# Mixture-of-experts rows in pairs of tiles, with the first weights as the stationary operand

## The chip, the cores and the metric

The kernel runs on one core of a Trainium2 chip. The metric is the device time of one execution in microseconds, as the median of several runs. Matrix products run on TensorE (PE; PEld is its weight load), elementwise work on VectorE (DVE), activations on ScalarE (ACT), and GpSimd (POOL) issues the indirect DMAs, that is gathers and scatters whose row numbers stand in a table. SyncE (SP) issues plain DMAs.

## What is computed

A block of a transformer over 2 x 1024 tokens of width 256: cross attention, and behind it a mixture of 8 experts of which every token takes 2.

```python
x = x + xattn(layernorm(x), ctx, ctx, Wq, bq, Wk, bk, Wv, bv, Wo, bo)   # 16 heads, 154 keys
xn = layernorm(x)
probs = softmax(xn @ router_w.T)            # 8 experts
vals, idx = top_k(probs, 2)
for e in range(8):
    w = sum(where(idx == e, vals, 0))
    h = gelu(xn @ w1[e].T)                  # 256 -> 1024
    out = out + w[:, None] * (h @ w2[e].T)  # 1024 -> 256
x = x + out
```

All is fp32. With the inputs given, the 4096 choices fall on the experts as 155, 473, 598, 1105, 160, 225, 467 and 913 rows.

## The kernel before, in words

The kernel is written by hand: every engine has its own program, and the engines meet at semaphores. An engine takes its instructions in the order in which they are written.

The attention part goes over 16 tiles of 128 tokens and stores two arrays in DRAM: `out` (the residual so far) and `rows` (the normalized tokens with the two router weights). Behind it VectorE makes tables from the router's choices: the rows are sorted by expert, and every expert's rows are filled up to a multiple of 128. A unit of 128 rows of one expert is a *slot*; there are at most 39 (`SLOTS`), and `t_used` says how many are used. `tok_i` holds the tokens of each slot, `t_pair` the expert of slots s and s+1, `t_split` which half of which expert's weights is to be prepared.

The expert part goes over the slots (`ff_slots`): slots 0 to 3 unrolled, 4 to 31 in a hardware loop of four slots, and from 32 on unrolled, each under an `If` that asks `t_used`. Loops use semaphore values from registers, unrolled slots constants.

Precision: a product of fp32 operands is made of three fp32r products, high x high, high x low and low x high, where the high part is the rounded operand and the low one the rest. So each operand needs two copies, made by one rounding copy and one subtraction.

One slot, engine by engine, in the order of each program:

- GpSimd, `slot` (line 434): gather the 128 rows of slot s+4 into one of four buffers (`gather`, line 422), after waiting until slot s's buffer is free; then wait for the output of slot s (`ys_made`) and for the preceding scatter to have landed (`added`), and scatter it with addition into `out` (line 445). From slot 32 on it also waits until its own scatter has landed. `wait_alone` is a wait with one more small instruction behind it where the value comes from a register.
- TensorE, `slot` (line 1205): transpose the gelu output of slot s (eight 128x128, line 1210); `row_transposes(s + 2)` (two, line 1164); `up(s + 1)`: 12 matmuls with the rows as the stationary operand and 512 columns of w1 streaming (line 1180), into one 128x1024 area of PSUM; `down(s)`: 24 matmuls with 256 columns (line 1193).
- ScalarE, `slot` (line 581): high part of the transposed gelu output (line 588), high part of the next expert's weights where `t_split` says so (line 562), gelu of slot s+1 (line 570).
- VectorE, `slot` (line 938): low part of the transposed gelu output (944), `take_rows(s + 2)` (919 to 932: high and low part of the transposed rows, the token numbers for the next gather, the row weights), low part of weights (868), output of slot s times its row weight (959).
- SyncE: loads of 2 MB (line 318), w1 and w2 of one expert together, each after the split of the expert before. Split weights of two experts fit on the core, chosen by the parity of the expert.

What is early or late in a program thus decides about the transfers too: the gather of slot s+4 stands behind the scatter of slot s-1.

## Time and profile before

| | |
|---|---|
| median of 3 runs | 510.18 us (509.72 to 511.18) |
| profiled execution, its own time | 508.37 us |
| its span, first to last instruction | 506.6 us |
| mean granted TensorE clock | 0.951 |
| TensorE, VectorE, ScalarE, GpSimd busy | 88%, 66%, 45%, 50% of the span |
| chain that ended last | TensorE 72%, VectorE 8%, DMA 5%, GpSimd 5%, issue 4% |
| attention part | up to about 208 us |
| tables, first gathers | about 208 to 238 us |
| expert part | about 238 us to the end |

A row of the profile names an engine, a line of the kernel, an operation and "output<-input". Times in the timeline are us from the start of the span, and the square brackets give the idle time of the engine before the instruction and what ended it ("issue" means that no wait shows). A granted clock of 1.00 is TensorE's 2.4 GHz, and 0.50 is 1.2 GHz. `big` is one large SBUF tensor of which raw weights, gathered rows, gelu output and slot output are parts; `KB` holds the split weights. Busy time is an average; what bounds a part is read from the chain of waits and from what an engine waited for.

### The profile page before, as it was taken

The page shows a single profiled execution, that of the slowest core. Times are in us where ns is not written, and L with a number is a line of the kernel's source. Part 1 is how long each engine was busy: PE and PEld are TensorE (multiplying, and loading weights), DVE is VectorE, ACT ScalarE, POOL GpSimd, SP SyncE. Part 2 cuts the span into 40 slices and gives each one's busy share as a digit, 9 for nine tenths or more (in the row PEclk, how much of TensorE's full clock was granted, in tenths as well). Part 3 has the DMA queues.
Part 4 walks back from the last instruction along what each step waited for, and adds up shares of the span by engine and source line. Part 5 has one row for each costly group of instructions (what it writes and reads, how often), then busy time and mean ns, then how long its engine had stood idle before and what let it go on. Part 6 is the DMA issues. An engine that isn't in the chain of part 4 may idle for free.

```text
span 506.6 us, 12153 instructions
## 1 busy us (share of the span) xinstructions
PE 447.3 (88%) x3485; PEld 390.4 (77%) x3486; DVE 335.3 (66%) x791; ACT 228.2 (45%) x387; POOL 255.5 (50%) x302
## 2 busy tenths in 40 slices
PE   5877999999999998217689999999999999999980
PEld 2576888888888885213579999999999889999970
DVE  1977999999999996597367474574336667333440
ACT  1165767767666675040445263442335544333220
POOL 3698878787787776105026344443333336333431
PEclk9799999999999999657989999999999999999986
DMA  8301112111112110501453526244222562222220
GB/s 239 132 26 43 58 60 85 52 54 60 55 59 83 52 64 33 186 3 52 167 186 64 189 44 197 46 113 121 41 42 42 190 204 43 40 42 42 38 40 10
DMA packets 23067, 41.72 MB, mean 82 GB/s; under 512 B 5792, under 2 KB 18720, under 8 KB 22016
## 3 DMA queue, kind: packets, MB, share of 16 engines
q1 hardware_dynamic: 12512, 28.67, 15.9%
q0 software_dynamic: 7056, 9.88, 11.5%
q10 hardware_dynamic: 3472, 2.83, 1.8%
q8 instruction: 15, 0.25, 0.2%
q14 instruction: 12, 0.10, 0.1%
HBM read 25.88 MB, written 9.19 MB: 69 GB/s over the span
## 4 chain that ended last, share of the span: by engine, by line
PE 72%; DVE 8%; DMA 5%; POOL 5%; issue 4%; ACT 2%; ACTq 1%; DVEq 0%; POOLq 0%; SPq 0%
PE ps_s L1193 18%; PE ps_s L1180 17%; PE ps_s L1031 10%; PE ps_t L1210 6%; PE ps_t L1046 6%; DMA big<-in_wexp 3%; PE ps_a L1064 3%; PE ps_c L1081 3%; POOL KB L250 2%; PE ps_a L997 2%; PE ps_a L1059 2%; PE ps_c L1164 2%; DMA xs<-in_x 2%; ACT KB L562 1%; PE ps_c L1093 1%
## 5 line engine op out<-in xcount | busy, mean ns | idle before, releaser
L445 POOL DMA_INDIRECT result<-big,rowtok x36 | 57.1, 1586 | 147.2 <-DVE big L959 74.9
L1193 PEld LDWEIGHTS ps_s<-KB,hidT 128*128 128x128 f32 x864 | 108.1, 190 | 5.8 <-issue 2.9
L1180 PE MATMUL ps_s<-KB,xgT 128*128 (+1 forms) x432 | 111.9, 409 | 0.6 <-issue 0.6
L1193 PE MATMUL ps_s<-KB,hidT 128*128 x864 | 109.4, 282 | 2.1 <-issue 2.1
L1180 PEld LDWEIGHTS ps_s<-KB,xgT 128*128 128x128 f32 x432 | 80.4, 193 | 17.6 <-issue 0.8
L588 ACT ACTIVATE hidT<-ps_t 128x512 fp32r<-128x512 f32 x72 | 39.1, 595 | 91.0 <-PE ps_t L1210 91.0
L1031 PE MATMUL ps_s<-KB 128*128 (+1 forms) x384 | 71.8, 323 | 8.9 <-POOL KB L349 5.5
L944 DVE TENSOR_TENSOR hidT<-ps_t,hidT 128x512 fp32r<-128x512 f32 x72 | 46.4, 686 | 35.2 <-ACT hidT L588 35.2
L570 ACT ACTIVATE big<-ps_s 128x1024 f32<-128x1024 f32 x36 | 36.9, 1024 | 69.7 <-PE ps_s L1180 68.8
L1031 PEld LDWEIGHTS ps_s<-KB 128*128 128x128 f32 x384 | 56.9, 193 | 13.2 <-issue 5.4
L959 DVE TENSOR_SCALAR big<-ps_s,wrow 128x256 f32<-128x256 f32 x36 | 17.4, 482 | 72.8 <-PE ps_s L1193 72.6
L422 POOL DMA_INDIRECT big<-rows,gtok x39 | 44.9, 1150 | 40.6 <-DVE gtok L877 22.9
L510 ACT ACTIVATE PT<-ps_t 128x512 f32<-128x512 f32 x80 | 47.5, 599 | 21.1 <-PE ps_t L1046 19.3
L360 POOL TENSOR_TENSOR half<-big 128x256 f32<-128x256 f32 x64 | 47.4, 741 | 15.2 <-ACT big L502 14.9
L702 DVE TENSOR_TENSOR big<-ps_s,mx 128x616 f32<-128x616 f32 x64 | 50.2, 785 | 1.2
L693 DVE TENSOR_REDUCE mx<-ps_s 128x4 f32<-128x616 f32 x64 | 50.4, 788 | 0.4 <-PE ps_s L1031 0.3
L868 DVE TENSOR_TENSOR KB<-big,KB 128x2048 f32 (+1 forms) x16 | 36.4, 2290 | 12.4 <-ACT KB L562 7.2
L1210 PE MATMUL ps_t<-id_sb,big 128*128 128x128 f32 x288 | 38.3, 277 | 6.7 <-ACT big L570 6.6
L502 ACT ACTIVATE big<-big 128x512 f32<-128x512 f32 x64 | 39.8, 625 | 1.0 <-DVE big L702 1.0
L1210 PEld LDWEIGHTS ps_t<-id_sb,big 128*128 128x128 f32 x288 | 32.8, 143 | 7.8 <-ACT big L570 7.5
L1046 PE MATMUL ps_t<-id_sb,big 128*128 128x128 f32 x256 | 38.2, 274 | 0.0
L562 ACT ACTIVATE KB<-big 128x2048 f32 (+1 forms) x16 | 30.2, 1912 | 8.7 <-DMA big<-in_wexp 8.7
(153 smaller groups left out, 596.5 us busy)
## 6 DMA issues: line engine op xcount, KB each, us to landing
big<-in_wexp SPq DMA_DIRECT2D x8, 2048.0 KB, 7.8
V_cur<-V_all SPq DMA_DIRECT2D x16, 384.0 KB, 2.6
result<-x SPq DMA_DIRECT2D x16, 128.0 KB, 1.7
rows<-xn SPq DMA_DIRECT2D x16, 128.0 KB, 2.1
xs<-in_x ACTq DMA_DIRECT2D x1, 1536.0 KB, 12.9
big<-rows,gtok POOLq DMA_INDIRECT x39, 2.8
result<-big,rowtok POOLq DMA_INDIRECT x36
xs<-in_x ACTq DMA_DIRECT2D x2, 256.0 KB, 5.8
```

The costliest lines, as they stand in the source:

```text
L360: pool.tensor_tensor(half[:, :, :], pm[u][:, heads, 0:64], pm[u][:, heads, 64:128], ALU.add).then_inc(half_made, 1)
L422: pool.indirect_dma_start(XG[:, u, :], None, rows, bass.IndirectOffsetOnAxis(gtok[:, u:u + 1], 0)).then_inc(xg_loaded[u], 16)
L445: pool.indirect_dma_start(out, bass.IndirectOffsetOnAxis(rowtok[:, u:u + 1], 0), ys[:, u % 2, :], None, compute_op=ALU.add).then_inc(added ...
L510: act.activation(PT[:, k, :, :], ps_t[(5 * u + k) % 2][:, :].rearrange("p (a n) -> p a n", a=4), ACT.Copy).then_inc(t_made, 1)
L693: dve.tensor_reduce(m, src, AX.X, ALU.max).then_inc(mx_made, 1)
L702: dve.tensor_tensor(dst, src, m.unsqueeze(3).to_broadcast([P, 2, 2, KEYS]), ALU.subtract).then_inc(diff_made, 1)
L944: dve.tensor_tensor(hidT[:, 1, 4 * a:4 * a + 4, :], ps_t[a][:, :].rearrange("p (a n) -> p a n", a=4), hidT[:, 0, 4 * a:4 * a + 4, :].bitca ...
L1031: last = mm(ps_s[q % 2][:, j, 0:2 * KEYS].rearrange("p (h k) -> p h k", h=2), a[:, u, g, :], rhs, start=k == 0, stop=k == 2)
L1046: last = pe.transpose(ps_t[(5 * u + k) % 2][:, j * P:(j + 1) * P], src, id_sb[:, :])
L1180: last = mm(ps_s[0][:, c, :], xgT[:, u % 2, a, k, :], w1[:, bass.ds(par, 1), w, k, 512 * c:512 * (c + 1)].squeeze(1), start=k == 0 and n = ...
L1193: last = mm(ps_s[1][:, u % 2, 0:D], hidT[:, a, j, :], w2[:, bass.ds(par, 1), w, j, :].squeeze(1), start=j == 0 and n == 0, stop=j == HJ - ...
L1210: last = pe.transpose(ps_t[j // 4][:, (j % 4) * P:(j % 4 + 1) * P], hid[:, j * P:(j + 1) * P], id_sb[:, :])
```

## The change

The expert part works on *pairs*: 256 rows of one expert, at most 23 (`PAIRS`), each with two halves of 128 rows. Pairs 0 to 3 are unrolled, 4 to 15 are the loop, and the rest stand under nested `If`s.

- `up`: a 128x128 block of w1 is the stationary operand and the 256 rows stream past. Its output has the hidden units on the partitions, so the transposes of the gelu output are gone. It is made in four parts of one PSUM bank each.
- gelu of each part goes to SBUF, and VectorE makes both its high and its low part (`turn`).
- `down`: the high part of the hidden rows is multiplied with high w2 and low w2 side by side in one matmul of 512 columns, and the low part with high w2. The half that belongs to low w2 lies in its own columns; ScalarE scales it by the row weight (`scale_low`) and VectorE adds it to the other.
- w1 has one split copy instead of two, w2 has two. The loads of w1 and w2 are separate, 1 MB each.
- Four row buffers are now two pairs' worth: GpSimd gathers for pair s+2 in iteration s, and TensorE transposes these rows in iteration s, between `up(s + 1)` and `down(s)`.
- The tables are in units of 256, `t_split` is made with them in front, and some large tables lie over the array of the input tokens.

```diff
-SLOTS = (2 * TOK + E * (P - 1)) // P
+PAIR = 2 * P
+PAIRS = (2 * TOK + E * (PAIR - 1)) // PAIR
+SLOTS = 2 * PAIRS
...
-WB = KC * HID + HJ * D
+W1, W2 = KC * HID, HJ * D
+WB = W1 + W2
...
+        xgT = sb("xgT", [P, 2, 2, KC, PAIR], f32r)
+        hid = big[:, o5:o5 + HID * 2].rearrange("p (b n) -> p b n", b=4)
+        y_low = big[:, o6 + 4 * D:o6 + 6 * D].rearrange("p (h d) -> p h d", h=2)
...
+        PARTS1 = [slice(k * HID + h * (HID // 2), k * HID + (h + 1) * (HID // 2)) for h in range(2) for k in range(KC)]
...
+        FF_LOOP = 2 * TOK // PAIR
...
+                pair(s, s, 0, lambda d: True)
+                    pair(4 * i + u, u, i, lambda d: True)
+            def remaining(s):
+                    pair(s, s % 4, s // 4, lambda d: s + d < PAIRS)
+                    if s + 1 < PAIRS:
+                        remaining(s + 1)
...
+            remaining(FF_LOOP)
...
                     for u in range(2):
-                        sp.wait_ge(xg_loaded[u], 16)
+                        sp.wait_ge(xg_loaded[u], 32)
                 if e:
-                    sp.wait_ge(w_lo, HALVES * e)
-                sp.dma_start(wraw, wexp[e]).then_inc(w_loaded, 16)
+                    sp.wait_ge(w1_lo, NP1 * e)
+                sp.dma_start(wraw1, wexp[e, :, 0:W1]).then_inc(w1_loaded, 16)
+                if e:
+                    sp.wait_ge(w2_lo, e)
+                sp.dma_start(wraw2, wexp[e, :, W1:WB]).then_inc(w2_loaded, 16)
...
         def _(pool):
...
             def gather(u):
-                pool.indirect_dma_start(XG[:, u, :], None, rows,
-                                        bass.IndirectOffsetOnAxis(gtok[:, u:u + 1], 0)).then_inc(xg_loaded[u], 16)
+                for h in range(2):
+                    n = 2 * (u % 2) + h
+                    pool.indirect_dma_start(XG[:, n, :], None, rows,
+                                            bass.IndirectOffsetOnAxis(gtok[:, n:n + 1], 0)).then_inc(xg_loaded[u % 2], 16)
...
             for u in range(2):
...
-            for u in range(4):
+            for u in range(2):
                 gather(u)
             for u in range(2):
...
-            def slot(s, u, i, has):
-                if has(4):
+            def pair(s, u, i, has):
+                if has(2):
...
                     wait_alone(gtok_made, s + 2)
                     wait_alone(xgT_made, s + 1)
                     wait_alone(wrow_made, s + 1)
                     gather(u)
...
-                wait_alone(ys_made, s + 1)
-                if not isinstance(s, int) or s >= 1:
-                    wait_alone(added, 16 * s)
-                pool.indirect_dma_start(out, bass.IndirectOffsetOnAxis(rowtok[:, u:u + 1], 0),
-                                        ys[:, u % 2, :], None, compute_op=ALU.add).then_inc(added, 16)
+                for h in range(2):
+                    wait_alone(ys_made, 2 * s + h + 1)
+                    if h or not isinstance(s, int) or s >= 1:
+                        wait_alone(added, 32 * s + 16 * h)
+                    pool.indirect_dma_start(out, bass.IndirectOffsetOnAxis(rowtok[:, u, h:h + 1], 0),
+                                            ys[:, 2 * (u % 2) + h, :], None, compute_op=ALU.add).then_inc(added, 16)
                 if isinstance(s, int) and s >= FF_LOOP:
-                    pool.wait_ge(added, 16 * (s + 1))
+                    pool.wait_ge(added, 32 * (s + 1))
...
         def _(act):
...
+            def split_w1(e):
+                act.wait_ge(w1_loaded, 16 * e + 16)
+                for cols in PARTS1:
+                    act.activation(ws1[:, 0, cols], wraw1[:, cols], ACT.Copy).then_inc(w1_hi, 1)
+            def split_w2(e, par):
+                act.wait_ge(w2_loaded, 16 * e + 16)
+                dst = ws2[:, par, 0, :] if isinstance(par, int) else ws2[:, bass.ds(par, 1), 0, :].squeeze(1)
+                act.activation(dst, wraw2, ACT.Copy).then_inc(w2_hi, 1)
+            split_w1(0)
+                for b in range(4):
+                    act.wait_ge(up_psum, 4 * s + b + 1)
+                    if not isinstance(s, int) or s >= 1:
...
+                    act.activation(hid[:, b, :], ps_s[b // 2][:, b % 2, :], ACT.Gelu).then_inc(hid_made, 1)
+            def scale_low(s, u, h):
+                act.wait_ge(down_psum, 2 * s + h + 1)
...
+                    act.wait_ge(ys_made, 2 * s + h - 1)
+                act.activation(y_low[:, h, :], ps_t[h][:, D:2 * D], ACT.Copy,
+                               scale=wrow[:, u, h, 3:4]).then_inc(low_made, 1)
+            split_w2(0, 0)
...
+            with act.If(to_split > 0):
+                split_w1(to_split % E)
+            def pair(s, u, i, has):
...
+                    with act.If(to_split >= E):
+                        e = to_split // E
+                        split_w2(e, e % 2)
+                    with act.If(to_split % E > 0):
+                        split_w1(to_split % E)
+                for h in range(2):
+                    scale_low(s, u, h)
...
+            split_w1(0)
...
+                n = 2 * (u % 2)
...
+                    dve.wait_ge(added, 32 * (s - 3))
...
+            def turn(s, u):
+                if not isinstance(s, int) or s >= 2:
+                    dve.wait_ge(down_psum, 2 * (s - 1))
+                for b in range(4):
...
+                    dve.wait_ge(hid_made, 4 * s + b + 1)
+                    dve.tensor_copy(hidT[u % 2][:, 0, js, :], src).then_inc(hidT_hi, 1)
+                    dve.wait_ge(hidT_hi, 4 * s + b + 1)
+                    dve.tensor_tensor(hidT[u % 2][:, 1, js, :], src, hidT[u % 2][:, 0, js, :].bitcast(fp32),
+                                      ALU.subtract).then_inc(hidT_lo, 1)
+            split_w2(0, 0)
...
+            turn(0, 0)
+            with dve.If(to_split > 0):
+                split_w1(to_split % E)
+            def pair(s, u, i, has):
...
+                    with dve.If(to_split >= E):
+                        e = to_split // E
+                        split_w2(e, e % 2)
+                    with if_used(dve, s + 1):
+                        turn(s + 1, (u + 1) % 4)
+                    with dve.If(to_split % E > 0):
+                        split_w1(to_split % E)
+                    take_rows(s + 2, (u + 2) % 4, has(4))
+                for h in range(2):
+                    dve.wait_ge(low_made, 2 * s + h + 1)
+                    if not isinstance(s, int) or s >= 2:
+                        dve.wait_ge(added, 32 * (s - 2) + 16 * (h + 1))
+                    dve.scalar_tensor_tensor(ys[:, 2 * (u % 2) + h, :], ps_t[h][:, 0:D], wrow[:, u, h, 3:4],
+                                             y_low[:, h, :], ALU.mult, ALU.add).then_inc(ys_made, 1)
...
             def row_transposes(s, u):
+                pe.wait_ge(xg_loaded[u % 2], 32 * (s // 2) + 32)
                 if not isinstance(s, int) or s >= 1:
                     pe.wait_ge(xgT_made, s)
+                for h in range(2):
+                    for c in range(KC):
+                        last = pe.transpose(ps_c[:, c * PAIR + h * P:c * PAIR + (h + 1) * P],
+                                            XG[:, 2 * (u % 2) + h, c * P:(c + 1) * P], id_sb[:, :])
                 last.then_inc(xgT_psum, 1)
...
+            PARTS = ((0, 0), (1, 0), (0, 1))
             def up(s, u, e):
                 pe.wait_ge(xgT_made, s + 1)
+                for j in range(HJ):
+                    if j % 4 == 0:
+                        pe.wait_ge(w1_lo, NP1 * e + 2 * (j // 4) + 2)
+                    if j % 2 == 0 and (not isinstance(s, int) or s >= 1):
+                        pe.wait_ge(hid_made, 4 * s + j // 2 - 3)
                     for k in range(KC):
                         for n, (a, w) in enumerate(PARTS):
+                            last = mm(ps_s[j // 4][:, j // 2 % 2, (j % 2) * PAIR:(j % 2 + 1) * PAIR],
+                                      w1[:, w, k, j * P:(j + 1) * P], xgT[:, u % 2, a, k, :],
...
+                    if j % 2:
+                        last.then_inc(up_psum, 1)
             def down(s, u, e):
...
+                pe.wait_ge(w2_lo, e + 1)
+                for h in range(2):
+                    if not isinstance(s, int) or s >= 1:
+                        pe.wait_ge(ys_made, 2 * s + h - 1)
+                    half_rows = slice(h * P, (h + 1) * P)
+                    for j in range(HJ):
+                        if h == 0 and j % 2 == 0:
+                            pe.wait_ge(hidT_lo, 4 * s + j // 2 + 1)
+                        mm(ps_t[h][:, :].rearrange("p (w d) -> p w d", w=2), hidT[u % 2][:, 0, j, half_rows],
+                           w2[:, bass.ds(par, 1), :, j, :].squeeze(1), start=j == 0, stop=j == HJ - 1,
+                           skip_group_check=True)
+                        last = mm(ps_t[h][:, 0:D], hidT[u % 2][:, 1, j, half_rows],
...
+                                  skip_group_check=True)
+                    last.then_inc(down_psum, 1)
...
             row_transposes(0, 0)
...
             up(0, 0, 0)
+            row_transposes(1, 1)
+            def pair(s, u, i, has):
...
                 if has(1):
                     with if_used(pe, s + 1):
                         up(s + 1, (u + 1) % 4, e1)
+                if has(2):
+                    row_transposes(s + 2, (u + 2) % 4)
                 down(s, u, e0)
...
```

## Rows read from the trace of the kernel before

**Rows 1.** The page: busy time, share of the span and instructions of each engine

```profile
PE 447.3 (88%) x3485; PEld 390.4 (77%) x3486; DVE 335.3 (66%) x791; ACT 228.2 (45%) x387; POOL 255.5 (50%) x302
```

**Rows 2.** Stretches: us, busy time of each engine, granted clock, DMA share, GB/s

```profile
320.00:360.00 40.00, 40.00 (x276) 36.85 (x275) 21.13 (x57) 16.28 (x20) 15.10 (x13) 1.00 0.38 92
```

**Rows 3.** Chain of waits in order of time, one slot of it: start, us, what

```profile
454.37 0.22 PE ps_c L1164 x2
454.59 2.81 PE ps_s L1180 x12
457.40 2.84 PE ps_s L1193 x24
460.23 0.88 PE ps_t L1210 x8
```

**Rows 4.** Groups by line and shape: busy, mean ns | idle before, releaser

```profile
L445 POOL DMA_INDIRECT result<-big,rowtok x36 | 57.1, 1586 | 147.2 <-DVE big L959 74.9 <-issue 41.5 <-DMA result<-big,rowtok 25.9
...
L944 DVE TENSOR_TENSOR hidT<-ps_t,hidT 128x512 fp32r<-128x512 f32 x72 | 46.4, 686 | 35.2 <-ACT hidT L588 35.2
...
L868 DVE TENSOR_TENSOR KB<-big,KB 128x2048 f32 x14 | 31.8, 2291 | 12.4 <-ACT KB L562 7.2 <-issue 5.1
...
L476 ACT ACTIVATE xnT<-ps_a 128x256 f32<-128x256 f32 x16 | 6.1, 379 | 9.0 <-PE ps_a L990 9.0
...
L660 DVE TENSOR_TENSOR KB<-big,KB 128x616 fp32r<-128x616 f32 x1 | 0.8, 801 | 0.0
...
L658 DVE CAST KB<-big 128x616 fp32r<-128x616 f32 x1 | 0.5, 480 | 0.0
```

**Rows 5.** Timeline inside the loop, VectorE and GpSimd: start, us, what [idle before]

```profile
330.66 0.48 DVE L959 TENSOR_SCALAR big<-ps_s,wrow 128x256 f32<-128x256 f32 x1
...
332.16 1.59 POOL L445 DMA_INDIRECT result<-big,rowtok  x1 [3.84 <-issue]
...
334.05 0.99 POOL L422 DMA_INDIRECT big<-rows,gtok  x1 [0.30 <-DVE gtok L921]
```

**Rows 6.** Timeline of the last slots, which are unrolled

```profile
474.47 1.59 POOL L445 DMA_INDIRECT result<-big,rowtok  x1 [3.10 <-DVE big L959]
...
479.34 0.99 POOL L422 DMA_INDIRECT big<-rows,gtok  x1 [3.28 <-issue]
...
490.31 4.63 PE L1193 MATMUL ps_s<-KB,hidT 128*128 x24 [2.09 <-issue]
...
494.98 0.48 DVE L959 TENSOR_SCALAR big<-ps_s,wrow 128x256 f32<-128x256 f32 x1 [3.97 <-PE ps_s L1193]
495.74 1.56 POOL L445 DMA_INDIRECT result<-big,rowtok  x1 [6.23 <-DVE big L959]
```

**Rows 7.** Line 422, the gather: from its issue to landing, all 39

```profile
DMA to landing us min/median/max: 2.7/2.8/6.2
```

**Rows 8.** Timeline after TensorE's long idle time near the start of the slots

```profile
254.85 1.84 PE L1210 MATMUL ps_t<-id_sb,big 128*128 128x128 f32 x8 [4.36 <-ACT big L570]
```

**Rows 9.** Stretches of 2 us after that idle time

```profile
256.00:258.00 2.00, 2.00 (x9) 1.81 (x8) 1.94 (x4) 1.08 (x2) 0.42 (x1) 0.50 0.27 49
...
260.00:262.00 2.00, 2.00 (x17) 1.92 (x16) 0.00 (x0) 1.03 (x1) 0.50 (x1) 1.00 1.03 442
```

**Rows 10.** Timeline: a gather beside a subtraction from SBUF to SBUF

```profile
267.80 2.29 DVE L868 TENSOR_TENSOR KB<-big,KB 128x2048 f32 x1 [0.52 <-issue]
268.11 2.85 POOL L422 DMA_INDIRECT big<-rows,gtok  x1 [0.30 <-issue]
```

**Rows 11.** Timeline: a weight load and the scatter that waited

```profile
303.96 0.33 SPq L318 DMA_DIRECT2D big<-in_wexp  x1
...
313.20 1.59 POOL L445 DMA_INDIRECT result<-big,rowtok  x1 [4.99 <-DMA result<-big,rowtok]
```

**Rows 12.** Timeline of the start: a table, and the first up product

```profile
219.31 1.46 DVE L842 TENSOR_TENSOR at_slot<-count_sb,slot_f 128x1248 f16<-128x1248 f32 x1
...
237.85 4.59 PE L1180 MATMUL ps_s<-KB,xgT 128*128 128x512 f32 x12 [0.57 <-issue]
```

More of the change, by code:

```diff
@@ L602, in _ @@
+            ff_pairs(act, pair)
         @block.vector
@@ L966, in _ @@
+            ff_pairs(dve, pair)
         @block.tensor
@@ L1185, in down @@
             def down(s, u, e):
                 par = e % 2
-                pe.wait_ge(w_lo, HALVES * e + HALVES)
-                pe.wait_ge(hidT_lo, 2 * s + 2)
-                if not isinstance(s, int) or s >= 2:
-                    pe.wait_ge(ys_made, s - 1)
-                for j in range(HJ):
-                    for n, (a, w) in enumerate(PARTS):
-                        last = mm(ps_s[1][:, u % 2, 0:D], hidT[:, a, j, :],
-                                  w2[:, bass.ds(par, 1), w, j, :].squeeze(1),
-                                  start=j == 0 and n == 0, stop=j == HJ - 1 and n == 2)
@@ L1203, in _ @@
             up(0, 0, 0)
-            def slot(s, u, i, has):
-                pair = pe.value_load(table(t_pair, s), min_val=0, max_val=E * E - 1)
-                e0, e1 = pair % E, pair // E
-                pe.wait_ge(hid_made, s + 1)
-                for j in range(HJ):
-                    last = pe.transpose(ps_t[j // 4][:, (j % 4) * P:(j % 4 + 1) * P], hid[:, j * P:(j + 1) * P],
-                                        id_sb[:, :])
-                last.then_inc(hidT_psum, 1)
-                if has(2):
-                    row_transposes(s + 2, (u + 2) % 4)
+            row_transposes(1, 1)
+            def pair(s, u, i, has):
+                both = pe.value_load(table(t_pair, s), min_val=0, max_val=E * E - 1)
+                e0, e1 = both % E, both // E
                 if has(1):
```

246 lines of the change are left out of this document (86 added, 160 removed).

## The prediction, made before the change was run

> **What bounds the kernel now.** I read the page first: the span is 506.6 us and TensorE is 88% busy [rows 1]. The engine table by stretches then says where: in the expert part a window of 40 us is full of TensorE work at a granted clock of 1.00, while VectorE has 21 and GpSimd 15 us of it [rows 2]. The diff touches only the tables behind the attention (from 219 us) and the expert part, so everything ahead of 219 us stays. The chain of waits over the expert part is TensorE alone, slot after slot [rows 3]: row transposes 0.22, up 2.81, down 2.84, hidden transposes 0.88, and 6.72 us from one slot to the next. There are 36 slots (36 scatters [rows 4]), so 242 us. GpSimd is not in that chain: its gather runs four slots ahead.
>
> **What the change does to TensorE.** The counts 155, 473, 598, 1105, 160, 225, 467, 913 need 2+4+5+9+2+2+4+8 = 36 slots of 128 now and 1+2+3+5+1+1+2+4 = 19 pairs of 256 afterwards. TensorE's work for a pair: up is 8 x 2 x 3 = 48 matmuls of 256 columns. The down product has that shape today, 24 of them in 2.84 on the chain, and I take 0.123 each with the hand-over between products, hence 5.9 us (two slots of up cost 5.6 today). Down is 16 matmuls of 512 columns (2.81 / 12 = 0.23) and 16 of 256 (0.123): 5.6 us, where two slots cost 5.7. Row transposes are four, 0.43. The 16 hidden transposes, 1.76 us, are gone [rows 3]. Sum 11.9 us against 13.44: TensorE's own work falls by 1.5 us a pair. Every matmul still has its own weight load in the trace (3485 and 3486 [rows 1]), also the successive ones that share a stationary block today, so I count no loads away.
>
> **What VectorE and ScalarE take on.** The gelu output lands in SBUF and VectorE makes both halves: four times a copy (128x616 in 0.48, so 0.41 for 512) and a subtraction (0.80, so 0.67): with waits 4.6 us. take_rows is twice as wide (2 x 0.69 by the 128x512 row, and 0.6 of small ones): 2.0. Two outputs 1.0. A pair that brings a new expert adds 2.3 for w2 and 4 x 0.62 for w1 [rows 4]. Together 7.6, or 12.4 with an expert. Were TensorE the bound, the six later changes of expert would each stick out some 1.3 us; in the forecast below they are hidden by its cycle of 18 us. ScalarE, scaled from 0.38 us for 256 columns [rows 4], has 4 x 0.6 for gelu, 2 x 0.38 for the low parts and some 4 for an expert's weights: 7 at most, beside the rest.
>
> **What is moved: the gather.** This is the step that decides. Today GpSimd at slot s gathers for slot s+4, and TensorE transposes those rows two slots later. After the change GpSimd at pair s gathers for pair s+2, into the two buffers just freed, and TensorE transposes these rows within its own iteration s, ahead of down(s). And GpSimd comes to this gather only after it has issued the second scatter of pair s-1, which waits until the first scatter has landed. So there is now a loop: first half of down(s-1), its output, scatter, landing, second scatter, two gathers, landing, transposes, first half of down(s). Its price, step by step, from the end of the first half of down:
> - output: ScalarE scales the low part (128x256 from PSUM, 0.38), VectorE joins (0.48), with hand-overs 1.0 [rows 4, 5];
> - to the scatter's start: in the loop 1.0 (330.66 + 0.48 = 331.14, scatter at 332.16); in unrolled slots 0.3 (494.98 + 0.48 to 495.74) [rows 5, 6];
> - until it has landed and the next starts: slots from 32 on wait for their own scatter before the next gather, and 474.47 to 479.34 is 4.87, of which the scatter's issue is 1.59 [rows 6]; the next step here is a scatter, not a gather, and I take 4.8, between 3.5 and 5.5;
> - second scatter 1.59, gap 0.3, first gather 0.99, gap 0.3: 3.2 [rows 5];
> - second gather to landing 2.8 [rows 7], and 0.3 to TensorE;
> - row transposes 0.4, first half of down 2.8.
> Sum 16.3 us at full clock in the loop, 15.6 unrolled, against 11.9 of TensorE work: TensorE idles 4.4 us before each set of row transposes.
>
> **What the idle time costs besides.** After 4.36 us of idle the eight hidden transposes at 254.85 took 1.84, where others take 0.88 to 1.04 [rows 3, 8], and in the window from 256 to 258 us the granted clock was 0.50, the 1.2 GHz level [rows 9]. After 2.09 us of idle the 24 matmuls at 490.31 took 4.63 instead of 2.84 [rows 3, 6], 1.8 us more. The restart lies inside my loop, so I add 1.6 (bounds 0 and 2.5, for how the fall lies to the restart): 17.9. The Trainium skill, TensorE: Matmul & The Clock Gate, section HAM oscillation, says that a kernel which waits for a DMA between groups of matmuls can start every group throttled; the rows agree. At full clock throughout, the pair would take 16.3.
>
> A gather also waits for VectorE: at 268.11 it took 2.85 instead of 0.99 and ended 0.87 after the 2.29 us subtraction from SBUF to SBUF that began at 267.80 [rows 10]. VectorE now has eight such operations of 0.4 to 0.7 us in each pair. A wait can't gain; bounds 0 and 1.5, taken 0.3 since their bulk falls before the gathers: 18.2 in the loop and 17.5 unrolled. The Trainium skill, SBUF — State Buffer, section SBUF: two separate sides (its "DVE blocks DMA" trap), names the same stall for copies from SBUF to SBUF.
>
> Weight loads: the scatter of 305.34, issued with a 2 MB load of 303.96 in flight, let the next start only at 313.20, 9.2 us after the load's issue [rows 11]. Loads are now 1 MB; less 1 MB at the 442 GB/s seen in [rows 9], 2.4 us, that is some 6.9 us (an estimate). Twelve come after the first two pairs. Those of w2 start about 5 us into an iteration and could hold the gathers from 10.0 to 11.9; those of w1 start after the gathers. A load in flight can't hasten them; bounds 0 and 3 us each, taken 0.6 as the mean of both kinds: 7 us.
>
> **The start.** at_slot and coded grow from 39 to 46 columns (+0.25 each on 1.46 [rows 12]); the split tables cost four small operations in front of the token list (+0.8) and the others shrink (-0.3): 1.0 us later. The second gather must be in before the first row transposes, take_rows is wider, but w1's shorter operations hold the first gather up less than 2.3 us: up(0) starts at 238.3 where it did at 237.85 [rows 12]. It takes 5.9 + 1.5 of low clock: 245.7. The rows of pair 1 are transposed only then (246.1), VectorE takes them (248.1), splits w2 (250.4), turns the four parts (255.0), and splits the first half of w1 for expert 1, since there is one copy of it (256.3). up(1) with a cold start 7.6, transposes 0.4, first half of down(0) 2.8: 267.
>
> **Sum.** 267 + 4 unrolled cycles x 17.5 + 12 loop cycles x 18.2 = 555.4. From pair 16 on GpSimd also waits for its second scatter to land before it gathers (+3.0 by 4.87 against 1.59 + 0.3 [rows 6]), and these gathers, of pairs that don't exist, still hold TensorE: 2 x 20.5 = 41, so 596.4. Then output 1.0, 0.3, 4.8 and the last scatter 1.6: 604.1. From the last scatter's end to the span's end it is 506.6 - 495.74 - 1.56 = 9.3 [rows 6]: 613.4. Loads 7: 620. The profiled execution took 508.37 for its 506.6; its own time after would be 622. The median of the runs shown is 1.8 over the profiled one, so 622 to 624; I say 622.
>
> **Rivals.**
> 1. TensorE stays the bound, as the change intends. For it: 11.9 us of work against 13.44. It needs the gathers landed 5.9 us after the end of down, and by the loop above the second scatter starts 1.0 + 1.0 + 4.8 - 2.8 = 4.0 after it, so the rows are there at 4.0 + 3.2 + 2.8 = 10.0, or at 8.0 if it waits for nothing but its own output (1.0 + 1.0). Time: up(1) from 256, then 7.6 + 17 x 11.9 + 2 x 6 and six experts x 1.3 = 485, tail 15: 500, so 502. This is faster than before. It decides if rows arrive within 5.9 us of the iteration's start. Chance 0.07.
> 2. The loop is as told but the clock stays at 1.00, or the first scatter lands so early that the second waits only for its own output (then 2.0 us less a pair). Either takes 29 to 37 us off: 585 to 593. For it: 4.8 is read from a wait that ended in a gather. Against: the clock fell after 4.4 and after 2.1 us of idle. Chance 0.23.
> 3. Loads, locks and VectorE add up: with an expert's change VectorE's 12.4 us come in front of the output. If each change costs 5 us and each pair 1 us more, 650. Chance 0.08.
> 4. Near no change (505 to 515): the gathers are late by less than 2 us on average. Chance 0.02.
> The forecast itself, 600 to 640, has 0.60.
>
> **Numbers.** Predicted 622. The range takes the forecast, rival 2 and part of rival 3: 574 to 648. About 0.3% is what a measurement of this kernel can tell from no change; faster by more 0.06, within 0.02, slower 0.92.
>
> **What would show it.** Right: TensorE idle 3 to 5 us in every pair, released by the gather's landing before the row transposes; 16 to 19 us from pair to pair; GpSimd's first and second scatters of a pair 4.8 apart with the DMA as releaser; granted clock near 0.85 in the expert part; 38 scatters. Wrong: row transposes that start right behind up, a VectorE chain that releases them instead, or scatters that lie 3 us apart.

## The result, and the profile after

The changed kernel takes 633.44 us (median, 631.0 to 634.25) against 509.95 for the kernel before on the same chip: a ratio of 1.2415, 95% interval 1.2387 to 1.2444. The forecast was 622, range 574 to 648, slower. The profiled execution took 631.0 us, for which the 622 was made, with a span of 629.0 us and a mean granted clock of 0.867.

The page of the changed kernel: busy time and the chain that ended last.

```profile
PE 463.2 (74%) x3429; PEld 406.4 (65%) x3430; DVE 368.5 (59%) x788; ACT 217.3 (35%) x417; POOL 271.0 (43%) x307
...
PE 42%; DMA 23%; issue 13%; POOL 9%; DVE 8%; ACT 2%; POOLq 1%; ACTq 0%; DVEq 0%
```

No engine is nearly full any more; against [rows 1] TensorE's share fell from 88% to 74%. Its busy time even rose, from 447.3 to 463.2 us, since matmuls at the 1.2 GHz level are longer: the kernel of e1 below has the same 3429 matmuls in 425.0 us of busy time, at a mean granted clock of 0.941. DMA landings, 5% of the chain before, are 23%.

Three of the waits of the changed kernel from 236 us on: engine and line, what it waited for, us in total, times, longest. Line 1192 is the row transposes, 468 the scatter.

```profile
...
PEld ps_c L1192 <- DMA big<-rows,gtok: 110.0, 19, 12.4
PE ps_c L1192 <- DMA big<-rows,gtok: 105.8, 19, 12.1
...
POOL result L468 <- DMA result<-big,rowtok: 54.4, 18, 3.5
```

TensorE waits for gathered rows 19 times, 105.8 us in all; GpSimd waits 18 times for the first scatter of a pair to land. In the kernel before no TensorE matmul waited for a gather after 236 us, and GpSimd waited for a scatter 5 times, 25.9 us in all [rows 4], off the chain. One quiet pair (no new expert) in the chain of waits, in order of time; the lines left out are the rest of the first half of down and pieces under 0.6 us:

```profile
397.15 3.79 DMA result<-big,rowtok
...
401.76 0.07 POOL result L468
...
402.15 1.13 issue
...
403.65 1.13 POOL big L444
404.78 0.30 issue
405.08 2.77 DMA big<-rows,gtok
407.85 0.04 issue
407.90 1.12 PE ps_c L1192 x4
409.01 0.43 PE ps_t L1226
...
412.75 0.48 ACT big L606
...
413.37 0.49 DVE big L990
...
414.88 3.91 DMA result<-big,rowtok
```

This is the loop that the prediction had set out: first scatter (397.15), its landing, second scatter (401.76, and its issue with the 1.13 behind it), two gathers (403.65, 405.08), landing, row transposes (407.90), half of down, ScalarE's scaling, VectorE's sum, next first scatter (414.88): 17.7 us. Line 444 is the gather, 1226 down, 606 the scaling and 990 the sum. In the place of [rows 3], where one TensorE product follows the other, TensorE has 4.7 of the 17.7 us.

The timeline of the same stretch shows the idle time of TensorE in brackets:

```profile
407.90 1.12 PE L1192 MATMUL ps_c<-id_sb,big 128*128 128x128 f32 x4 [4.50 <-DMA big<-rows,gtok]
```

and the engine table by 2 us (us, busy time and count of PE, PEld, DVE, ACT, POOL, then granted clock, DMA share, GB/s) shows the clock behind it, and behind the next such wait:

```profile
408.00:410.00 2.00, 2.00 (x8) 1.81 (x9) 0.95 (x3) 0.00 (x0) 0.00 (x0) 0.50 0.00 0
410.00:412.00 2.00, 2.00 (x11) 1.73 (x10) 0.73 (x4) 0.00 (x0) 0.00 (x0) 0.83 0.00 0
426.00:428.00 2.00, 1.89 (x7) 1.80 (x8) 0.74 (x3) 0.00 (x0) 0.00 (x0) 0.50 0.88 225
428.00:430.00 2.00, 2.00 (x7) 1.63 (x6) 0.95 (x5) 0.00 (x0) 0.00 (x0) 0.50 0.71 299
430.00:432.00 2.00, 2.00 (x10) 1.74 (x9) 0.00 (x0) 0.00 (x1) 0.00 (x0) 0.71 0.00 0
```

After the first wait (4.5 us) the clock is back at 1.00 within some 3 us, after the second (5.1 us) after some 5. How long the clock stays low, one case of which is in [rows 9], thus varies from pair to pair.

### The profile page after: what moved, and what is told of

Same layout as the page of the kernel before. It is cut to its first block, busy times and chain, and to the rows that moved or that the text cites. A ratio compares the mean times of both kernels' runs of the same rounds, so it can differ in the third digit from the quotient of the medians.

```text
span 629.0 us, 11042 instructions
## 1 busy us (share of the span) xinstructions
PE 463.2 (74%) x3429; PEld 406.4 (65%) x3430; DVE 368.5 (59%) x788; ACT 217.3 (35%) x417; POOL 271.0 (43%) x307
## 4 chain that ended last, share of the span: by engine, by line
PE 42%; DMA 23%; issue 13%; POOL 9%; DVE 8%; ACT 2%; POOLq 1%; ACTq 0%; DVEq 0%
DMA result<-big,rowtok 13%; DMA big<-rows,gtok 9%; PE ps_t L1226 8%; PE ps_s L1059 8%; PE ps_t L1074 5%; PE ps_t L1229 4%; POOL big L444 3%; PE ps_c L1192 3%; PE ps_s L1209 2%; PE ps_a L1092 2%; PE ps_c L1109 2%; POOL KB L267 2%; PE ps_a L1025 2%; PE ps_a L1087 2%; DVE big L990 1%
## 5 line engine op out<-in xcount | busy, mean ns | idle before, releaser
L1209 PE MATMUL ps_s<-xgT,KB 128*128 128x256 f32 x912 | 113.4, 285 | 10.9 <-DVE KB L905 9.4
L1209 PEld LDWEIGHTS ps_s<-xgT,KB 128*128 128x128 f32 x912 | 111.5, 193 | 12.1 <-DVE KB L905 9.7
L1192 PE MATMUL ps_c<-id_sb,big 128*128 128x128 f32 x84 | 21.1, 399 | 105.8 <-DMA big<-rows,gtok 105.8
L606 ACT ACTIVATE big<-ps_t,wrow 128x256 f32<-128x256 f32 x38 | 18.0, 474 | 223.4 <-PE ps_t L1229 223.4
L990 DVE SCALAR_TENSOR_TENSOR big<-ps_t,wrow,big 128x256 f32<-128x256 f32 x38 | 18.4, 484 | 100.4 <-ACT big L606 100.4
L1226 PE MATMUL ps_t<-KB,HTb 128*128 x160 | 71.3, 474 | 0.0
L598 ACT ACTIVATE big<-ps_s 128x512 f32<-128x512 f32 x76 | 44.6, 595 | 73.0 <-PE ps_s L1209 72.9
L1226 PE MATMUL ps_t<-KB 128*128 x144 | 64.0, 475 | 0.0
L937 DVE CAST xgT<-ps_c 128x512 fp32r<-128x512 f32 x21 | 14.5, 691 | 74.2 <-PE ps_c L1192 74.2
L533 ACT ACTIVATE PT<-ps_t 128x512 f32<-128x512 f32 x80 | 47.5, 599 | 20.6 <-PE ps_t L1074 18.7
L1229 PE MATMUL ps_t<-KB,HTb 128*128 x160 | 51.1, 320 | 0.0
L1229 PE MATMUL ps_t<-KB 128*128 x144 | 45.6, 317 | 0.0
L1226 PEld LDWEIGHTS ps_t<-KB,HTb 128*128 128x128 f32 x160 | 37.8, 236 | 8.9
```

Of the source, the lines that this page charges most:

```text
L533: act.activation(PT[:, k, :, :], ps_t[(5 * u + k) % 2][:, :].rearrange("p (a n) -> p a n", a=4), ACT.Copy).then_inc(t_made, 1)
L598: act.activation(hid[:, b, :], ps_s[b // 2][:, b % 2, :], ACT.Gelu).then_inc(hid_made, 1)
L1192: last = pe.transpose(ps_c[:, c * PAIR + h * P:c * PAIR + (h + 1) * P], XG[:, 2 * (u % 2) + h, c * P:(c + 1) * P], id_sb[:, :])
L1209: last = mm(ps_s[j // 4][:, j // 2 % 2, (j % 2) * PAIR:(j % 2 + 1) * PAIR], w1[:, w, k, j * P:(j + 1) * P], xgT[:, u % 2, a, k, :], start= ...
L1226: mm(ps_t[h][:, :].rearrange("p (w d) -> p w d", w=2), hidT[u % 2][:, 0, j, half_rows], w2[:, bass.ds(par, 1), :, j, :].squeeze(1), start= ...
L1229: last = mm(ps_t[h][:, 0:D], hidT[u % 2][:, 1, j, half_rows], w2[:, bass.ds(par, 1), 0, j, :].squeeze(1), start=False, stop=j == HJ - 1, s ...
```

## The experiments

My theory: the pair is bound by the loop through the late gather, and 1.6 us of it is the fall of TensorE's clock. Rivals: the layout of 256 rows with VectorE's new work costs the time; the clock or the weight loads do it alone. In the diffs "-" is the changed kernel unless said otherwise.

**Gather one pair earlier (e1).** The move alone undone, everything else of the change kept:

```diff
+            pool.wait_ge(gtok_made, 2)
+            pool.wait_ge(xgT_made, 1)
+            pool.wait_ge(wrow_made, 1)
+            gather(2)
             def pair(s, u, i, has):
-                if has(2):
-                    wait_alone(gtok_made, s + 2)
-                    wait_alone(xgT_made, s + 1)
-                    wait_alone(wrow_made, s + 1)
-                    gather(u)
+                if has(3):
+                    wait_alone(gtok_made, s + 3)
+                    wait_alone(xgT_made, s + 2)
+                    wait_alone(wrow_made, s + 2)
+                    gather(u + 1)
```

> The changed kernel with one edit: GpSimd gathers for pair s+3 instead of s+2 in its iteration s, so the rows are asked for one pair earlier and the loop down - scatter - landing - second scatter - gather - row transposes - down is cut. Nothing is left out. Theory (the loop over the late gather is the bound): TensorE's 11.9 us a pair bound the kernel again, with some 1.3 us for each change of expert: 495 to 515 us, and TensorE waits for no gather after the start. Rival (TensorE's clock, VectorE's new work or the weight loads bound the pair by themselves): 590 us or more.

Measured: 499.55 us, ratio to the kernel before 0.981 (0.9788 to 0.9832). So 134 us of the 633 hang on the place of the gather, and without that the change is 1.9% faster than before. Engine table of this kernel in the stretch from 300 to 340 us (columns as above):

```profile
300.00:340.00 40.00, 40.00 (x284) 37.38 (x284) 27.64 (x61) 14.76 (x25) 19.86 (x16) 1.00 0.46 103
```

TensorE is full at clock 1.00, as in [rows 2]. It needs no further buffer: the rows of pair s+1 have been taken by the time GpSimd comes to its iteration s.

**The kernel before, with only the late gather (e5).** The same move put into the kernel before ("-" is that kernel):

```diff
-            for u in range(4):
+            for u in range(2):
                 gather(u)
...
-                if has(4):
-                    wait_alone(gtok_made, s + 2)
+                if has(2):
+                    wait_alone(gtok_made, max(s, 1) if isinstance(s, int) else s + 0)
                     wait_alone(xgT_made, s + 1)
                     wait_alone(wrow_made, s + 1)
-                    gather(u)
+                    gather((u + 2) % 4)
```

> The kernel before with only the move of the gather: GpSimd gathers for slot s+2 instead of s+4 in its iteration s. Nothing is left out, slots of 128 rows stay. Theory (the move alone costs the time, not the pairs): from the end of down 0.5 output, 1.0 to the scatter, 1.6 + 0.3, 2.8 to the gather's landing, 0.3; then row transposes, up and down at a clock that has fallen, 5.9 + 1.8: 14.1 us a slot instead of 6.7, some 750 us (720 to 780). Rival (the pairs' layout and VectorE's work cost it): 505 to 520.

Measured: 778.59 us (ratio 1.5288, 1.5203 to 1.5373), inside the 720 to 780. Timeline of that kernel, GpSimd and TensorE:

```profile
502.87 0.99 POOL L422 DMA_INDIRECT big<-rows,gtok  x1 [0.30 <-issue]
505.75 0.69 PE L1164 MATMUL ps_c<-id_sb,big 128*128 128x128 f32 x2 [5.43 <-DMA big<-rows,gtok]
506.13 4.23 PE L1180 MATMUL ps_s<-KB,xgT 128*128 x12
...
514.72 1.59 POOL L445 DMA_INDIRECT result<-big,rowtok  x1 [10.86 <-issue]
516.61 0.99 POOL L422 DMA_INDIRECT big<-rows,gtok  x1 [0.30 <-issue]
519.49 0.69 PE L1164 MATMUL ps_c<-id_sb,big 128*128 128x128 f32 x2 [5.44 <-DMA big<-rows,gtok]
```

13.74 us from one slot's gather to the next. In the kernel before it is 6.72, from this gather to the one at 334.05 in [rows 5]:

```profile
327.33 0.99 POOL L422 DMA_INDIRECT big<-rows,gtok  x1 [0.30 <-issue]
```

The up product takes 4.2 us at the low clock where [rows 3] has 2.8. With slots of 128 rows the loop is paid 36 times, with pairs 19 times: the pairs soften the late gather, they don't cause the loss. e1 and e5 together refute the rival that the layout costs the time.

**One scatter for each pair (e2).** The first half's scatter is gone:

```diff
-                for h in range(2):
+                for h in (1,):
                     wait_alone(ys_made, 2 * s + h + 1)
-                    if h or not isinstance(s, int) or s >= 1:
-                        wait_alone(added, 32 * s + 16 * h)
+                    if not isinstance(s, int) or s >= 1:
+                        wait_alone(added, 16 * s)
```

> The changed kernel without the scatter of each pair's first half (left out: half of the output rows are never added). The second scatter then waits for its own output instead of the landing of the first. Theory: it starts 4.8 us after the first half of down instead of 6.8, so every pair is 2.0 us shorter, and the last two unrolled ones as well: 18 x 2.0 = 36 us less than the changed kernel's 633, that is 590 to 602. Rival (the first scatter's landing is not in the loop, the gathers themselves or VectorE are late): within 5 us of 633.

Measured: 581.65 us, 52 less than the changed kernel instead of 36, and below the 590 to 602. The landing of the first scatter is in the loop, the rival falls. What I had missed is that the shorter wait also saves clock: the mean granted clock is 0.899 instead of 0.867. Timeline of this kernel, one quiet pair, GpSimd and TensorE:

```profile
365.71 1.62 POOL L468 DMA_INDIRECT result<-big,rowtok  x1 [10.21 <-issue]
367.64 0.99 POOL L444 DMA_INDIRECT big<-rows,gtok  x1 [0.30 <-issue]
368.93 0.95 POOL L444 DMA_INDIRECT big<-rows,gtok  x1 [0.30 <-issue]
...
371.79 0.66 PE L1192 MATMUL ps_c<-id_sb,big 128*128 128x128 f32 x4 [2.51 <-DMA big<-rows,gtok]
```

The engine table of this kernel over that pair (columns as above; the granted clock is the number behind the five engines):

```profile
364.00:380.00 16.00, 13.49 (x100) 12.53 (x99) 7.63 (x17) 3.91 (x8) 3.56 (x3) 1.00 0.14 25
```

The next scatter follows at 380.13, 14.4 us after 365.71: that is my sum at full clock, 16.3, less 2.0. After an idle time of 2.5 us the clock stayed at 1.00 here. In the very next pair of this kernel, after 2.44 us, it did not, and that pair took 15.9 us:

```profile
380.00:395.00 15.00, 12.56 (x78) 11.37 (x77) 7.11 (x16) 2.95 (x6) 3.55 (x3) 0.89 0.14 26
```

After 2.09 us it had fallen too, in the kernel before behind the idle time of [rows 6]:

```profile
492.00:494.00 2.00, 2.00 (x11) 2.00 (x11) 0.00 (x0) 0.00 (x0) 0.00 (x0) 0.51 0.05 12
```

So an idle time of that length can go either way. The saving is uneven as well. In the loop the seven quiet pairs take 14.7 us on average instead of 18.7, but the five in which w2 of a new expert is split take 19.7 instead of 20.6: the first gather of these takes 2.4 to 2.8 us instead of 1.0, and the rows come late all the same.

**TensorE kept busy while it waits (e3).**

```diff
-                pe.wait_ge(xg_loaded[u % 2], 32 * (s // 2) + 32)
                 if not isinstance(s, int) or s >= 1:
                     pe.wait_ge(xgT_made, s)
+                if not isinstance(s, int) or s >= 2:
+                    for _ in range(20):
+                        mm(ps_c[:, :].rearrange("p (a n) -> p a n", a=4), ones_bf[:, :],
+                           ones_bf[:, :].unsqueeze(1).to_broadcast([P, 4, P]), start=True, stop=True)
+                pe.wait_ge(xg_loaded[u % 2], 32 * (s // 2) + 32)
```

> The changed kernel with 20 matmuls of 512 columns of ones (about 4.3 us at full clock), written to a PSUM area that the row transposes overwrite, in front of the wait for the gathered rows of each pair from the third on. TensorE's idle time is filled, the wait for the rows stays. Theory (of the loop's time 1.6 us is the fall of the clock after the idle time): the granted clock stays at 1.00, the loop is 1.6 us shorter, 18 x 1.6 = 29 us: 600 to 610. Rival (the low clock lies in time that is waited anyway): 630 to 636.

Measured: 609.34 us, 24 less and inside the 600 to 610, at a mean granted clock of 0.938. Timeline of this kernel:

```profile
381.47 4.49 PE L1191 MATMUL ps_c<-ones_bf 128*128 128x512 bf16 x20
...
383.92 0.99 POOL L444 DMA_INDIRECT big<-rows,gtok  x1 [0.30 <-issue]
386.70 0.66 PE L1196 MATMUL ps_c<-id_sb,big 128*128 128x128 f32 x4 [0.73 <-DMA big<-rows,gtok]
...
392.48 1.62 POOL L468 DMA_INDIRECT result<-big,rowtok  x1 [7.57 <-issue]
```

The rows are still late, but the transposes take 0.66 instead of 1.12 us, and from them to the next scatter it is 5.8 us instead of 7.0 in the changed kernel's pair above. So filling the waits gives back 24 of the 633 us with the gathers as late as they are. It doesn't fill all of them: in pairs with a new expert TensorE still idles up to 2.8 us behind the filler. In quiet pairs of the loop, at a granted clock of 1.00, the way from the transposes to the next scatter is 5.7 to 5.8 us.

**What holds up the second scatter and the gathers (e4, e6, e7, e10).** Over the twelve loop pairs the timelines of GpSimd and TensorE, of one profiled execution each, give these means in us. The columns after the first are the legs of the loop: issue of the second scatter, its end to the second gather's start, from there to the row transposes, from these to the next first scatter.

| kernel | first to second scatter | its issue | to the second gather | to the transposes | to the next scatter | pair |
|---|---|---|---|---|---|---|
| forecast | 4.8 | 1.6 | 1.6 | 3.1 | 6.8 | 18.2 with 0.3 for locks |
| changed | 4.67 | 2.34 | 1.80 | 3.06 | 7.60 | 19.46 |
| e4, hidden rows from PSUM | 4.74 | 2.14 | 1.63 | 3.14 | 7.61 | 19.26 |
| e6, w2 in four pieces | 4.80 | 1.89 | 1.77 | 3.44 | 7.61 | 19.50 |
| e7, small loads | 4.80 | 2.29 | 1.78 | 2.87 | 7.70 | 19.44 |
| e10, e6 and e7 | 4.67 | 2.01 | 1.79 | 2.85 | 7.60 | 18.93 |

The profiled executions are not all typical of their kernel: 631.0 us is the lowest of the changed kernel's four, 635.1 the highest of e6's five (629.9 to 635.1); e4, e7 and e10 had 629.3, 629.0 and 624.1. Differences of two or three us in the totals below can't be told from that spread. e9 and e10 were timed on another chip than e4 and e6 to e8; the kernel before took 510.7 us there and 509.8 here.

The second scatter's issue is 0.7 us longer on average than the first one's, 1.62. Timeline of the changed kernel's VectorE in a pair that brings a new expert (the split of w2):

```profile
437.95 2.29 DVE L913 TENSOR_TENSOR KB<-big,KB 128x2048 f32 x1 [2.13 <-ACT KB L590]
```

and of its GpSimd in the same stretch:

```profile
438.69 3.05 POOL L468 DMA_INDIRECT result<-big,rowtok  x1 [2.97 <-DMA result<-big,rowtok]
```

The scatter (3.05 us) lies over VectorE's subtraction from SBUF to SBUF (2.29 us), as the gather did in [rows 10]. e4 lets the copy and the subtraction for the hidden rows read the up product from PSUM, before gelu; the subtraction's other source, the high part, stays in SBUF:

```diff
-                    src = hid[:, b, :].rearrange("p (j n) -> p j n", j=2)
+                    src = ps_s[b // 2][:, b % 2, :].rearrange("p (j n) -> p j n", j=2)
...
-                        pe.wait_ge(hid_made, 4 * s + j // 2 - 3)
+                        pe.wait_ge(hidT_lo, 4 * s + j // 2 - 3)
```

> The changed kernel, but VectorE takes both parts of the hidden rows from PSUM (the raw up product) instead of from the gelu output in SBUF (left out: what gelu does to the hidden rows; ScalarE still computes it, and nobody uses it). Same number of operations, the copy 0.69 instead of 0.43 us, none with an SBUF source only. Theory (GpSimd's scatters and gathers are held up while VectorE works from SBUF to SBUF): the second scatter and the two gathers take 1.6, 1.0 and 1.0 us again in pairs without a new expert, some 0.5 us a pair: 620 to 628. Rival (the longer issues have another cause, or the lock costs nothing on the loop): 630 to 638.

Measured: 630.17 us, just at the edge of the rival's range: the total doesn't tell them apart, since 3 us is little more than its spread. The timeline does. The quiet pairs' second scatter is 1.58 in e4 where the changed kernel has up to 2.06, and the stretch to the second gather is 1.62 instead of 1.74 to 1.85. So the hold-up is real, worth 0.1 to 0.6 us in a quiet pair. Whether the copies or the subtractions cause it, e4 doesn't separate.

e6 cuts the long subtraction:

```diff
-                dve.tensor_tensor(lo, wraw2, hi.bitcast(fp32), ALU.subtract).then_inc(w2_lo, 1)
+                for n in range(4):
+                    c = slice(n * W2 // 4, (n + 1) * W2 // 4)
+                    last = dve.tensor_tensor(lo[:, c], wraw2[:, c], hi[:, c].bitcast(fp32), ALU.subtract)
+                last.then_inc(w2_lo, 1)
```

> The changed kernel with VectorE's subtraction for the low part of w2 in four pieces of 512 columns instead of one of 2048. Nothing is left out. Theory (in pairs that bring a new expert the second scatter waits for the end of this 2.29 us subtraction from SBUF to SBUF): the scatters of 2.9 to 3.3 us become about 2, some 1.2 us less in five to seven pairs: 6 to 9 us less, 624 to 628. Rival (the weight load in flight is what makes these pairs 2 us longer): 631 to 635.

Measured: 630.27 us (ratio 1.2371, 1.2336 to 1.2406), 3 less: outside the 624 to 628, and just below the rival's 631 to 635. The scatter's issue fell as said, 3.0 to 2.0 in those pairs, but in four of the pairs with a new expert the landing of the second gather rose from 3.4 to 3.7 us to 4.2 to 5.8: the gathers that start sooner fall into the load of w2. Timeline of SyncE and TensorE in such a pair of the changed kernel:

```profile
440.27 0.33 SPq L338 DMA_DIRECT2D big<-in_wexp  x1
447.30 1.12 PE L1192 MATMUL ps_c<-id_sb,big 128*128 128x128 f32 x4 [6.99 <-DMA big<-rows,gtok]
```

and in the same pair of e6:

```profile
446.44 0.33 SPq L338 DMA_DIRECT2D big<-in_wexp  x1
453.25 1.12 PE L1195 MATMUL ps_c<-id_sb,big 128*128 128x128 f32 x4 [6.98 <-DMA big<-rows,gtok]
```

In these four pairs the transposes start 6.7 to 7.0 us after the load's issue in the changed kernel and 6.4 to 7.3 us after it in e6. The load is issued when the subtraction is done (here at 440.24), and cutting the subtraction doesn't move that. In the profiled execution the pair is no shorter for it.

e7 takes the traffic away:

```diff
-                sp.dma_start(wraw1, wexp[e, :, 0:W1]).then_inc(w1_loaded, 16)
+                n = W1 // 16 if e else W1
+                sp.dma_start(wraw1[:, 0:n], wexp[e, :, 0:n]).then_inc(w1_loaded, 16)
...
-                sp.dma_start(wraw2, wexp[e, :, W1:WB]).then_inc(w2_loaded, 16)
+                sp.dma_start(wraw2[:, 0:n], wexp[e, :, W1:W1 + n]).then_inc(w2_loaded, 16)
```

> The changed kernel, with the weight loads after expert 0's cut to 128 of 2048 columns each (left out: most of the weights of experts 1 to 7; the splits run as before on what is there). Theory as forecast (loads in flight cost 7 us in all, by holding up landings): 624 to 628. If the loads explain all that the pairs with a new expert take over the quiet ones (16 us in the loop): 613 to 620. Rival (the loads fly beside the loop, the lock costs it all): 631 to 635.

Measured: 628.73 us, 4.7 less by the medians, 2.0 by the profiled executions, where I had put in 7 for the loads: just outside the 624 to 628, and far from 613 to 620. The way to the transposes falls to 2.87 us on average, and to 2.9 in the four pairs where it was 3.4 to 3.7; the scatters of 3 us stay, and the pair of the loop is as long as before: what one leg gives, the others take back.

> The changed kernel with both edits that gave little alone (630.3 and 628.7 us): the subtraction for w2 in four pieces, and weight loads after expert 0's cut to 128 columns (left out: most of the weights of experts 1 to 7). Theory (in pairs with a new expert the second scatter is held by the subtraction, and where it is not, the gathers are held by the load that is then in flight, so each hides the other): the pairs with a new expert lose 1.3 us of scatter and keep the gathers' 2.9 us to landing: 619 to 625, more than the 3.1 and 4.7 us of the two alone added up or about that. Rival (TensorE's clock takes back what the loop wins): 627 to 630.

Measured: 623.44 us (ratio 1.2204, 1.2172 to 1.2235), inside the 619 to 625 and 10.0 less than the changed kernel, where the two alone give 3.2 + 4.7 = 7.9; by the profiled executions it is 6.9, of which the twelve loop pairs give 12 x 0.53 = 6.4. Each alone left the pair where it was. The gain sits where the theory puts it: the five loop pairs in which w2 is split take 20.6 us on average in the changed kernel, 20.4 in e6, 20.3 in e7 and 19.4 in e10, the seven quiet ones 18.7, 18.9, 18.9 and 18.6. So a scatter that gets through sooner sends its gathers into the load that follows the same subtraction, and gains once that load is small. This rests on one profiled execution of each; the sums of the medians alone don't prove it.

**A better version (e8, e9).** On top of e1:

```diff
             row_transposes(0, 0)
+            row_transposes(1, 1)
             pe.wait_ge(pairs_made, 1)
             read_used(pe)
             up(0, 0, 0)
-            row_transposes(1, 1)
```

> The kernel with the gather one pair earlier (499.6 us), and TensorE transposes the rows of pair 1 ahead of the first up product instead of behind it, so that VectorE takes these rows and splits w2 of expert 0 while TensorE works. Nothing is left out. Theory (TensorE's 9.4 us of idle time before the second up product is VectorE's queue behind the late transposes): it shrinks by take_rows 2.0, w2 2.3 and part of the turning of the first pair, 4 to 6.5 us less, for 0.5 more in front: 493 to 496. Rival (w1 of expert 1 is what is late, by its load or its copy on ScalarE): 499 to 500.

Measured: 495.97 us (ratio 0.9732, 0.9691 to 0.9773), 3.6 less than e1, at the upper end of the 493 to 496. The second up product (40 of its 48 matmuls) and the idle time before it, in the timeline of e1:

```profile
254.57 7.59 PE L1214 MATMUL ps_s<-xgT,KB 128*128 128x256 f32 x40 [9.43 <-DVE KB L910]
```

and in that of e8:

```profile
250.04 8.61 PE L1214 MATMUL ps_s<-xgT,KB 128*128 128x256 f32 x48 [3.08 <-DVE KB L910]
```

The idle time falls from 9.4 to 3.1 us, but the first up product starts 1.2 us later (240.02 against 238.78), and is slower.

e9 moves the waits at the end of each pair from 16 on behind the nested conditions:

```diff
                     if s + 1 < PAIRS:
                         remaining(s + 1)
+                    if eng in tail:
+                        eng.wait_ge(added, 32 * (s + 1))
                     eng.nop()
...
-                if isinstance(s, int) and s >= FF_LOOP:
-                    pool.wait_ge(added, 32 * (s + 1))
```

> The kernel with the early gather and the early transposes of pair 1 (495.97 us), and GpSimd no longer waits at the end of each pair from 16 on for its second scatter to land; these waits stand at the end, behind the nested conditions. Nothing is left out. Theory (in the last pairs the gathers for pairs that don't exist stand behind that wait and hold TensorE's last down product and the last scatters): 3 to 6 us less, 490 to 493. Rival (the end is bound by TensorE and the last scatter alone): 495 to 497.

Measured: 492.19 us, inside the 490 to 493, ratio 0.9633 (0.9617 to 0.9649) to the kernel before. In the last pairs the first gather's idle time ended by "issue" or VectorE, 3.5 and 4.7 us in e8, is 0.3 us. This beats both kernels, and it does all their work.

## Why the prediction was right, and where its terms were off

Step by step, the changed kernel's trace against the forecast's own numbers.

- TensorE's work of a pair: 11.9 us forecast. In e1 the chain has up 5.6 to 5.7 where I had 5.9 (for example 269.10 to 274.71), transposes 0.44, down 5.6, together 11.65. Right, and rival 1 (502 us, if the gathers came in time) is what e1 measured, 499.6.
- Matmuls and weight loads: 3429 and 3430, each matmul with its own load. Right: no load is saved where two successive matmuls share a block of w1.
- The start: first scatter forecast at 268.3 (267 + 1.0 + 0.3), measured 268.64. Right.
- Unrolled pairs 17.5: from 268.64 to 339.47 in four, 17.7.
- Loop pairs 18.2: 19.46, from 339.47 to 573.02 in twelve. This is the term that was too small, by 15 us, for 7 of which the loads stood as a term of their own. The table above splits it: the clock leg 7.6 instead of 6.8, the second scatter 2.34 instead of 1.6, the way to the second gather 1.80 instead of 1.6, against 0.3 for all locks. The landings, 4.67 and 3.06, were right to 0.15.
- The clock: 1.6 forecast from two idle times of the kernel before ([rows 6, 8]). The leg that holds it, from the transposes to the next scatter, is 7.6 on average here, 7.0 to 8.2 pair by pair. At full clock I had 5.2 for this leg, and e3's quiet pairs show 5.7 to 5.8. So some 1.8 us are the clock's (7.6 less 5.8), 1.2 to 2.4 pair by pair and within the bounds 0 to 2.5, and the other 0.6 was missing from my full-clock terms: in e3's pair above the transposes take 0.66 where I had 0.4, the rest is the half of down and the hand-overs.
- The loads: 7 us forecast. They lengthen the way to the transposes in pair 1 (5.0 us, in e7 2.9) and in four loop pairs (3.4 to 3.7, in e7 2.9), together some 5 us.
- The locks: 0.3 forecast, some 0.95 measured. I had looked at the eight short operations and reasoned that they mostly come before the gathers. The long subtraction for w2 falls on the second scatter in all five loop pairs that have one (2.9 to 3.3 us instead of 1.6), and I had not placed it. Its row stood in [rows 10].
- Last pairs 20.5: 20.64 and 20.56 (573.02, 593.66, 614.22). Right, with the cause given: GpSimd waits for the second scatter.
- The end: the last scatter came 6.9 us after the one before instead of 4.8, and from its end to the span's end it is 6.3 us instead of 9.3. These two nearly cancel, and I did not follow them up.
- The signs that I had named: the releaser of TensorE's waits, the 4.8 between the scatters, the 38 scatters and a granted clock near 0.85 (0.85 to 0.86 from 260 to 600 us) are there. Two were too tight: TensorE idles 4.5 to 7.1 us before the transposes of a loop pair, 5.7 on average, instead of 3 to 5, and from pair to pair it is 17.7 to 20.9 us instead of 16 to 19.

Rival 2's parts turned out to be linked. A loop shorter by 2.0 us (e2) is shorter by 2.9 us a pair over the 18 pairs, 3.9 in the quiet pairs of the loop, where the clock falls less often or for less time. Rival 3 named loads, locks and VectorE together; with the clock they gave the 15 us of the loop pairs, not 30.

The Trainium skill, TensorE: Matmul & The Clock Gate, section HAM oscillation, describes groups of matmuls that start throttled after each wait for a DMA. This trace agrees: granted clock 0.50 behind the waits, and 24 us back in e3. Its page SBUF — State Buffer, section SBUF: two separate sides, says that GpSimd can't write descriptors while VectorE copies fp32 from SBUF to SBUF in its fast mode; the trace agrees that work of VectorE in SBUF holds scatters and gathers, and shows it for a subtraction with two SBUF inputs (3.05 us beside 2.29). For the copies alone no run here shows it.

## What to carry to other kernels

When the unit of work doubles and the number of buffers stays, the transfers lose a stage of lead. Write down for each transfer what its queue does before it and in which iteration its reader stands; if the reader is in the same iteration, all latencies between lie in series, and the engine's share of work says nothing. Here the cure cost no memory, only the order of one program.

And add up the series before looking at the saving: 1.5 us less work for TensorE in each pair stood against a loop of 16 us that the late gather closed.

## What the runs showed that I had not expected

- Filling the wait with matmuls of ones was worth 24 us of 633, although TensorE did 20 more matmuls in each pair from the third on and the rows came no sooner.
- An idle time of 2.5 us left the clock at 1.00 (e2), 2.44 us in the next pair (e2) and 2.09 us (before) did not, and after 4.5 and 5.1 us it took some 3 and 5 us to come back. Which one it is could not be told from the length of the idle time.
- A scatter of 128 rows with addition took 3.6 us at least and 3.9 in the median from issue to landing, against 2.7 and 3.0 for a gather; up to 7.9 and 5.9.
- Behind the issue of a 1 MB weight load the gathered rows came 6.4 to 7.3 us later whether the gathers were issued 1 us sooner or not (changed kernel and e6), so cutting the hold-up alone gained nothing there.
